# Spectral block: products of chunks 8 to 14 kept on chip, first-sample terms of chunks 12 to 15 copied from tile to tile

**Profiler page.** The page is one execution under the profiler, slowest core; times in us unless marked ns, Lnnn a source line. Parts: engine busy times, 40 slices in busy tenths (PEclk is TensorE's granted clock), DMA queues, the critical chain, the costliest instruction groups (busy, mean ns, idle before and its releaser), DMA issues.

```text
span 884.5 us, 19981 instructions
## 1 busy us (share of the span) xinstructions
PE 774.6 (88%) x7794; PEld 535.7 (61%) x7794; DVE 549.7 (62%) x1752; ACT 390.4 (44%) x586; POOL 428.7 (48%) x422
## 2 busy tenths in 40 slices
PE   0788999999998966667699999999999999999995
PEld 0577778887885845556355555655556565565552
DVE  5997898888502322222137777767777676777666
ACT  0454555545620100000026556565655655665664
POOL 0786778777810000000015556555655655655765
PEclk9977999989956988888699999999999999999999
DMA  9798998989799999999695587686776777675542
GB/s 347 274 326 295 315 296 281 297 291 312 251 323 418 378 417 420 408 416 406 222 262 176 195 293 233 225 286 214 261 252 227 239 265 244 230 267 198 202 168 119
DMA packets 126735, 248.76 MB, mean 281 GB/s; under 512 B 8370, under 2 KB 83762, under 8 KB 114610
## 3 DMA queue, kind: packets, MB, share of 16 engines
q1 hardware_dynamic: 122946, 242.48, 77.5%
q10 hardware_dynamic: 3696, 5.01, 1.6%
HBM read 176.03 MB, written 71.43 MB: 280 GB/s over the span
## 4 chain that ended last, share of the span: by engine, by line
PE 25%; POOL 25%; issue 17%; DVE 15%; DMA 15%; ACT 2%; SPq 0%; ACTq 0%; POOLq 0%; DVEq 0%
POOL arena L554 14%; DMA arena<-in_w_spec 11%; POOL l_r L546 10%; DVE ln_st L1133 6%; DVE gn_st L1086 6%; PE ps L619 5%; PE ps L603 4%; PE ps L699 3%; PE ps L585 3%; PE ps L796 2%; PE ps L805 1%; DMA arena<-in_x 1%; PE ps L667 1%; PE ps L831 1%; PE ps L854 1%
## 5 line engine op out<-in xcount | busy, mean ns | idle before, releaser
L546 POOL TENSOR_TENSOR l_r<-l_w,minus_half 128x8 f32<-128x8 f32 x64 | 105.4, 1647 | 373.8 <-DVE l_w L1125 373.8
L554 POOL TENSOR_TENSOR arena<-arena 128x1024 f32<-128x1024 f32 x63 | 149.5, 2373 | 3.2 <-ACT arena L1030 3.1
L1008 ACT ACTIVATE arena<-ps,gn_cur 128x1024 f32<-128x1024 f32 x64 | 71.3, 1115 | 145.6 <-PE ps L805 145.6
L1238 DVE TENSOR_TENSOR arena<-ps,arena 128x1024 f32<-128x1024 f32 x64 | 78.4, 1225 | 90.0 <-PE ps L854 89.7
L796 PE MATMUL ps<-arena,skip_s 128*128 128x512 f32 x256 | 121.2, 596 | 5.0 <-issue 3.8
L1133 DVE BATCH_NORM_STATS2 ln_st<-ps 128x6 f32<-128x128 f32 x512 | 108.0, 282 | 26.1 <-PE ps L585 26.1
L699 PE MATMUL ps<-arena,extra 128*16 128x128 f32 x2048 | 83.0, 322 | 39.4 <-DMA arena<-in_w_spec 36.0
L1253 DVE BATCH_NORM_STATS2 l_st<-ps 128x6 f32<-128x128 f32 x512 | 107.1, 283 | 0.0
L913 ACT ACTIVATE extra<-ps 128x512 f32<-128x512 f32 x128 | 76.3, 596 | 69.5 <-DVE ln_st L1133 68.8
L699 PEld LDWEIGHTS ps<-arena,extra 128*16 128x16 f32 x2048 | 69.2, 114 | 53.2 <-DMA arena<-in_w_spec 38.9
L585 PE MATMUL ps<-c_ident,arena 128*128 128x128 f32 x512 | 79.6, 306 | 22.4 <-POOL arena L493 22.0
(11 more groups left out here) (80 smaller groups left out, 1089.2 us busy)
## 6 DMA issues: line engine op xcount, KB each, us to landing
arena<-in_x SPq DMA_DIRECT2D x63, 1024.0 KB, 6.2
arena<-in_w_spec SPq DMA_DIRECT2D x11, 4224.0 KB
out_dram<-arena SPq DMA_DIRECT2D x63, 512.0 KB, 3.4
arena<-spec_x SPq DMA_DIRECT2D x32, 512.0 KB, 7.1
spec_x<-arena SPq DMA_DIRECT2D x126, 128.0 KB, 3.4
spec_x<-arena SPq DMA_DIRECT2D x62, 256.0 KB, 2.7
arena<-in_w_spec SPq DMA_DIRECT2D x15, 1024.0 KB, 22.0
arena<-spec_x SPq DMA_DIRECT2D x8, 1024.0 KB
```

What stands on the lines that cost most here:

```text
L546: nc.gpsimd.tensor_tensor(l2_r[i % 2][:, :], l2_w[i % 2][:, 3, :], minus_half[:, :], ALU.pow)\
L554: nc.gpsimd.tensor_tensor(ob[i % 2], r2[i % 2], xb[:, k * STEP:(k + 1) * STEP], ALU.add)\
L1238: nc.vector.tensor_tensor(rr[i % 2], banks(6 if last and n < B * STEPS - 1 else 2, 2), g[i % 4], ALU.add).then_inc(s_r, 1)
```

**Starting point.**

| what | value |
|---|---|
| median of 3 runs | 884.68 us (884.14 to 885.09) |
| profiled execution: its time, its span | 886.34 us, 884.5 us |
| busy in the span: TensorE, VectorE, ScalarE, GpSimd | 88%, 62%, 44%, 48% |
| mean granted TensorE clock | 0.923 of full |
| DMA over the span | 248.76 MB, 281 GB/s |

**Reference program.**

```python
# x: (8, 128, 64, 128)
def block(x):                                   # applied to group_norm(x); x is added to what it returns
    y = layernorm_over_channels(x, ln1_g, ln1_b)
    xf = sht(y)                                 # rfft over longitude, Legendre over latitude
    w = w_spec_r + 1j * w_spec_i                # (128, 128, 32, 32)
    yf = einsum('bihw,oihw->bohw', xf[:, :, :32, :32], w)
    yf = pad(yf, to 64 degrees and 65 orders)
    y = isht(yf)                                # inverse Legendre, then irfft
    y = gelu(y + conv1x1(x, skip_w, skip_b))
    z = layernorm_over_channels(y, ln2_g, ln2_b)
    z = conv1x1(gelu(conv1x1(z, fc1_w, fc1_b)), fc2_w, fc2_b)
    return gelu(y + z)
```

**Modification.** The products of chunks 8 to 14 get tiles of their own (`kept`), which lie over the first-stage spectra `x_spec` that are no longer read. During the product stage chunks 8 to 11 store only the first sample's two rows to `spec_y`; the rows of chunks 12 to 15 for the first sample are copied straight into `yt`, one DMA for each quarter of the terms and each part (real, imaginary). All 16 rows of chunks 8 to 14 and of chunk 15 are stored to `spec_y` later, in the queue of SyncE behind the first two turns of the first sample's spectrum, and the second sample's terms are read behind that. On TensorE the inverse of chunks 12 to 14 moves ahead of the product of chunk 15. The first sample's chunk 15 goes through a second scratch buffer and is read into `z_t` by DMAs of its own behind the turns. The last chunk's weights are cut into pieces of 8, 12, 8 and 5 terms (before 8, 8, 8, 9), a quarter of the weights of chunk 3 is asked for one step sooner, and the fillers change from 5 and 5 to 3 and 4.

```diff
+KEPT = CHUNKS // 2 - 1
+LAST_PIECES = ((0, 8), (8, 20), (20, 28), (28, TERMS))
+        spectra = sb("x_spec", CHUNKS * 2 * B * TERMS)
+        kept = spectra[:, 0:KEPT * 9 * C].rearrange("p (j k) -> p j k", j=KEPT)
+        def last_chunk_rows(k0, k1):
+            per = LAT // 2 // TURNS
+            return (z_t[CHUNKS - 1:128:CHUNKS, per * k0 * C:per * k1 * C].rearrange("p (n o) -> p n o", o=C),
+                    scratch[1].rearrange("(n a j o) -> a n j o", a=8, j=CHUNKS, o=C)
+                    [:, per * k0:per * k1, CHUNKS - 1, :])
+        def product_tile(j):
+            return kept[:, j - CHUNKS // 2, :] if CHUNKS // 2 <= j < CHUNKS - 1 else ys[j % 2]
+        def first_rows(j, q):
+            t0, t1 = QUARTERS[q]
+            return (spec_y[0:2 * B:B, j, t0:t1, :].rearrange("p t o -> p (t o)"),
+                    product_tile(j)[32 * q:32 * q + 16:B, 0:(t1 - t0) * C])
+        def straight_rows(j, q, r):
+            t0, t1 = QUARTERS[q]
+            return (yt[64 * r + t0:64 * r + t1, j, :],
+                    product_tile(j)[32 * q + B * r:32 * q + B * r + 1, 0:(t1 - t0) * C])
+        def kept_rows(q):
+            t0, t1 = QUARTERS[q]
+            return (spec_y[:, CHUNKS // 2:CHUNKS - 1, t0:t1, :].rearrange("p j t o -> p j (t o)"),
+                    kept[32 * q:32 * q + 16, :, 0:(t1 - t0) * C])
...
 # SyncE
+            sp.wait_ge(s_leg, 2 * B - 3)
+            load_piece(3, 3, 0)
...
-            load_weights(3, 3)
+            for k in range(1, 4):
+                load_piece(3, 3, k)
...
-            for e in range(2):
-                sp.wait_ge(s_yo[e], 64 * (CHUNKS // 2 - e))
-            for r in range(2):
-                dst, src = product_rows(0, r, CHUNKS - SLOTS, CHUNKS - 1)
-                sp.dma_start(dst, src).then_inc(s_yt1, 16)
+            park_chunks(CHUNKS - SLOTS, CHUNKS - 1, s_zd3, 1, s_zo)
             sp.wait_ge(s_ya, CHUNKS)
             sp.wait_ge(s_yd, CHUNKS)
-            for q in (2, 3):
+            for q in range(4):
+                dst, src = straight_rows(CHUNKS - 1, q, 0)
+                sp.dma_start(dst, src).then_inc(s_straight[1], 16)
+            sp.wait_ge(s_zo, 32 * SLICES)
+            turn_spectrum(0, 0)
+            load_pixels(0, 1)
+            turn_spectrum(1, 0)
+            sp.wait_ge(s_yt0, 32)
+            sp.wait_ge(s_yt2, 32)
+            sp.wait_ge(s_straight[0], 128 * (SLOTS - 1))
+            for q in range(4):
+                dst, src = kept_rows(q)
+                sp.dma_start(dst, src).then_inc(s_rest, 16)
+            sp.wait_ge(s_straight[1], 128)
+            for q in range(4):
                 dst, src = chunk_rows(CHUNKS - 1, q)
-                sp.dma_start(dst, src).then_inc(s_yo[1], 16)
-            park_chunks(CHUNKS - SLOTS, CHUNKS - 1, s_zd3, 1, s_zo3)
-            sp.wait_ge(s_yo[1], 64 * CHUNKS // 2)
-            dst, src = product_rows(0, 0, CHUNKS - 1, CHUNKS)
-            sp.dma_start(dst, src).then_inc(s_yt, 16)
-            load_pixels(0, 1)
-            park_chunks(CHUNKS - 1, CHUNKS, s_zd, SLICES, s_zo)
-            sp.wait_ge(s_zo3, 32)
-            sp.wait_ge(s_zo, 32 * SLICES)
-            for k in range(TURNS):
-                turn_spectrum(k, 0)
-                if k == 0:
-                    load_products(1)
+                sp.dma_start(dst, src).then_inc(s_rest, 16)
+            sp.wait_ge(s_zo3, 16)
+            sp.wait_ge(s_zx[1], 16)
+            dst, src = last_chunk_rows(1, 2)
+            sp.dma_start(dst, src).then_inc(s_zn[1], 16)
+            turn_spectrum(2, 0)
+            sp.wait_ge(s_rest, 128)
+            load_products(1)
             load_pixels(0, 2)
+            turn_spectrum(3, 0)
             load_pixels(0, 3)
+            sp.wait_ge(s_zx[2], 16)
+            sp.wait_ge(s_zx[3], 16)
+            dst, src = last_chunk_rows(2, 4)
+            sp.dma_start(dst, src).then_inc(s_zn[2], 16)
...
 # TensorE
-                    stay_warm(2, 5)
+                    stay_warm(2, 4)
                 if i % 2 == 0:
                     pe.wait_ge(s_zx[i // 2], 16 * b + 16)
+                    if first:
+                        pe.wait_ge(s_zn[min(i // 2, 2)], 16)
...
+            pe.wait_ge(s_zd, SLICES - 1)
+            pe.wait_ge(s_straight[0], 128 * (SLOTS - 1))
+            inverse_chunks(CHUNKS - SLOTS, CHUNKS - 1, 6).then_inc(s_il3, 1)
             product(CHUNKS - 1, 1, SLOTS - 1, CHUNKS // SLOTS, False, MODES)
-            pe.wait_ge(s_zd, SLICES - 1)
-            pe.wait_ge(s_yt1, 32)
-            inverse_chunks(CHUNKS - SLOTS, CHUNKS - 1, 6).then_inc(s_il3, 1)
-            stay_warm(2, 5)
+            stay_warm(2, 3)
             pe.wait_ge(s_ya, CHUNKS)
             pe.wait_ge(s_yd, CHUNKS)
-            pe.wait_ge(s_yt, 32)
+            pe.wait_ge(s_straight[1], 128)
             inverse_chunks(CHUNKS - 1, CHUNKS, 4).then_inc(s_il, 1)
...
 # ScalarE
             for j in range(CHUNKS):
                 copy_product(j)
-                store_chunk(j, range(2 if j == CHUNKS - 1 else 4))
+                if j < CHUNKS - SLOTS:
+                    store_chunk(j)
+                else:
+                    act.wait_ge(s_ya, j + 1)
+                    act.wait_ge(s_yd, j + 1)
+                    for q in range(4):
+                        for r in range(j == CHUNKS - 1, 2):
+                            dst, src = straight_rows(j, q, r)
+                            nc.scalar.dma_start(dst, src).then_inc(s_straight[j == CHUNKS - 1], 16)
...
-            act.wait_ge(s_yo[1], 64 * CHUNKS // 2)
-            dst, src = product_rows(0, 1, CHUNKS - 1, CHUNKS)
-            nc.scalar.dma_start(dst, src).then_inc(s_yt, 16)
+            act.wait_ge(s_zd, SLICES)
+            nc.scalar.dma_start(scratch[1].rearrange("(p r j o) -> p r j o", p=128, r=2, o=C)[:, :, CHUNKS - 1, :],
+                                z_lat.rearrange("p (r j) o -> p r j o", r=2)[:, :, CHUNKS - 1, :]).then_inc(s_zo3, 16)
+            act.wait_ge(s_zo3, 16)
+            act.wait_ge(s_zx[0], 16)
+            dst, src = last_chunk_rows(0, 1)
+            nc.scalar.dma_start(dst, src).then_inc(s_zn[0], 16)
...
 # VectorE
-            copy_product(CHUNKS - 1)
             dve.wait_ge(s_il3, 1)
             slice_chunks(CHUNKS - SLOTS, CHUNKS - 1, 6).then_inc(s_zd3, 1)
+            copy_product(CHUNKS - 1)
```

**After the run.** Run time went up by 1.6%.

The changed kernel takes 898.20 us (median of 4 runs, 896.40 to 902.83) against 884.69 before: 1.6% slower, ratio 1.0161 with a 95% interval of 1.0119 to 1.0203. Its profiled execution took 896.40 us, with a span of 894.6 us.

A forecast was written before the change was run, and what follows sets the result against it. The kernel was taken to wait for the spectral weights until about 424 us, then to be latency bound. The first sample starts some 6 us sooner, 1 us is given back: net 5 off, 879.7 us (873.5 to 885.0).

The forecast's parts named there:

- the size of the give-back: Before the second sample's terms: 1.9 MB kept must be stored first, 4.5 us at 417 GB/s, taken as 1 us of wait.
- The rival that the prediction named: Behind the product stage: chunk 14's copies land late, stores delay second sample's terms 7 us or more, 887 us; slower had 0.12.
- the last chunk's own read: Before the first sample: it replaces most of the turn of 4.20 us, about 2 us less.
- The new order on TensorE: End of product stage: last product waits for chunk 14's direct copies (421 to 423 us), ends at 427, one us later.
- The product stage loses bytes and time: Full stretch: seven samples' rows for seven chunks go, 1.66 MB, 4.0 us at 417 GB/s; last weights land near 420.
- The direct copies replace two trips by one: Behind the last weights: chunks 12 to 14 lose one of two trips, store 5.19 and load 5.42 us; another 2 us off.
- the terms of the prediction up to there: Up to chunk 15's inverse: weights 4.0 us sooner, last product one us later, warm-up 2.9 less, one trip less 2.
- from its end to this inverse: Last product to chunk 15's inverse: warm-up of 7.27 us shrinks to 4.4, 2.9 off, and 2 from one trip less.

**Why the prediction was wrong.**

The forecast was 5 us faster, 879.7 us (873.5 to 885.0); the kernel got 13.5 us slower, 898.2.

**Main cause.** The change takes the stores of seven chunks out of the product stage and puts them, 1.9 MB, between the last product and the second sample. There they run at 105 to 113 GB/s and hold up everything that is asked for with them: the first sample's last 32 KB took 16.65 us to arrive (2.19 us with the store asked for behind it), TensorE idled 17.60 us, and the second sample's terms were taken 60.3 us behind the start of chunk 14's product, against 41.7 before. With the stores alone put back into the product stage the kernel took 886.9 us, within the interval of the kernel before (ratio 1.0016, 0.9992 to 1.0039): this one part of the change makes the loss of 1.6%.

**The step that failed: the size of the give-back.** The prediction put the late store at 4.5 us, 1.9 MB at the 417 GB/s of the weight stream, and took 1 us of wait for it. At the 105 GB/s that was measured, 1.9 MB are 18 us, and with the stores put back into the product stage the second sample's terms were taken 14.4 us sooner behind the start of chunk 14's product (45.9 us in place of 60.3). The weights are spread over all 128 partitions; each of the four late stores reads 16 neighbouring ones. With the store read from 16 partitions that lie seven apart, and all else the same, the stretch moved 351 and 254 GB/s in place of 183 and 122, and the kernel took 893.3 us. So the narrow source makes a part of the loss, half of it by the ratios to the kernel before (1.0081 and 1.0161). What makes the other half stays open: the volume, or the last chunk's own four stores, which still read 16 neighbouring partitions there and landed only when the first sample's last read did, at 447.3 and 447.4 us. Inside the product stage stores of the same narrow shape cost little: with them there the stage took 135.4 us up to chunk 14, without them 132.7. The Trainium skill, page "SBUF — State Buffer", section "Door 1: The DMA port swizzle", says that a DMA's bandwidth depends on how many of 16 ports its partitions reach, and that partitions 0 to 15 reach four, for about 109 GB/s at most; the trace agrees, with 105 to 112 GB/s where the store ran nearly alone.

**The rival that the prediction named** (the stores delay the second sample's terms by 7 us or more, 887 us) was the right mechanism with too small a price. It came first through a path that the prediction counted as a gain: the last chunk's own read, taken as some 2 us shorter than the turn of 4.20, became 16.65 us behind the store, with the DMA engines at a busy share of 0.94 to 1.05. To let this read go first doesn't help: the kernel that did so took 908.9 us and idled 20.31 us for the second sample's terms.

**The new order on TensorE** was said to make the last product end one us later than before. Counted from the first product of the stage, it ended at 155.3 us against 151.9, so 3.4 us later; behind the start of chunk 14's product, 22.5 us against 16.1. It waited for the direct copies of chunk 14, whose eight requests took 5.87 us to issue, and the last to land another 4.81 us, and then ran all its terms in 4.39 us, at a granted clock of 0.50 to 0.64. With the stores put back and that order undone as well, the terms of the second sample came 4.3 us sooner than with the stores alone put back.

**What held.** The product stage loses bytes and time about as said: from its first product to that of chunk 14 it took 132.7 us against 135.8, so 3.0 of the 4.0 us by then. The direct copies replace two trips by one. Up to the inverse of chunk 15 the sum held, though by two errors that cancel: the terms of the prediction up to there give 3.9 us sooner, and counted from the first product it started at 160.8 us against 164.9, so 4.2 us sooner. The last product ended 3.4 us later and not one, and from its end to this inverse 7.5 us fell away (5.5 us against 13.1) and not 4.9. But this gain ended in the idle stretch and, without the late store, in a lower clock: with the stores and the order undone the first sample started 2.8 us sooner than before, TensorE then ran at a granted clock of 0.50, and the second sample's terms came at 41.6 us against 41.7. That kernel's ratio to the kernel before is 1.0001 (0.9975 to 1.0027): what is left of the change, the direct copies, the last chunk's own path, the other pieces of the last weights and the fewer fillers, is worth nothing in sum that can be measured here.

**What to carry to other kernels.**

Traffic taken out of a full stretch has to go somewhere: look at what is asked for behind it, in other queues too, and at which of these transfers an engine waits for. Price a moved transfer by its own shape, partitions first, and not by the rate of the stream that it leaves. In the profile, read the DMA share beside the GB/s: here a share near 1.0 with 110 GB/s was a narrow store, and other transfers waited behind it. A full share at a low rate alone doesn't name the cause: in the kernel before, without that store, the stretch from 445 to 450 us has a share of 1.11 with 205 GB/s.

**What the runs showed of the hardware.**

- A store that reads 16 neighbouring partitions moved 105 to 112 GB/s with the DMA engines busy 96 to 98% of the time; the weights went at 404 GB/s with a share of 1.03.
- A read of 32 KB issued on ScalarE's queue took 2.19 us with a free path, 9.92 behind the spread store, and 16.65 behind the narrow one on SyncE's queue: another queue didn't get it past the store.
- Eight requests for copies of 4 KB kept ScalarE's queue busy for 5.87 us, 0.63 to 0.93 us each; the four requests of the store that they replace took 2.93 us. Splitting a copy by quarter and part made each one smaller and the issue longer.
